# A convolution and attention kernel on eight cores: fc1 lags its norm by nine slots, fc2 shares a bank with the projection, and the convolution transposes x as it came

## The diff under test

fc1 of a tile moves from the slot after its norm to the ninth slot after it, and fc2 to the tenth, where the query part and the projection of the same tile are; fc2 and the projection add up in one PSUM bank, and one operation of VectorE adds bank and bias to x1. The tail becomes ten slots of fc1, fc2, query and projection. The convolution's input is x as it was loaded, of two images at once: the scale of the first norm is applied when the result is added to x1, and its offsets, with the positional term, are added by VectorE as it takes the transposed x out of PSUM. The opening now holds images 0 and 1 up to the convolution of that group, and image 0's result; images 2 and 3 (and the result of image 1) go into the gaps of the first slots. Loads come in the order image 0, image 1, circulant matrices, weights, images 2 and 3. The attention output is mixed and scaled in place in `v_q`. Left out of the diff below are the shared buffers, the renamed views of x1, and the orders of the other three engines, which follow the one shown.

```diff
-LAG_QKV, LAG_FC2, LAG_KEY, LAG_A, LAG_FOLD, LAG_QA = 1, 2, 2, 2, 3, 9
-XN_RING, SPLIT_RING, VQ_RING = LAG_QA + 1, 2, LAG_QA - 1
-O_RING, SQ_RING, OT_RING = 6, 3, 3
+LAG_QKV, LAG_KEY, LAG_A, LAG_FOLD, LAG_QA = 1, 2, 2, 3, 9
+LAG_FC1, LAG_FC2 = LAG_QA, LAG_QA + 1
+XN_RING, SPLIT_RING, VQ_RING = LAG_QA + 1, LAG_FC1 + 1, LAG_QA
...
+SOONER = [0, 0, 1, 1, 1, 2, 2]
+SLOTS = NT + LAG_FC2
...
-KEEP_FIRST, KEEP_LAST, KEEP_LATE = 16, 6, 2
-KEEP = dict(mean=4, var=3, fwd=1, conv=3, back=4)
+KEEP_FIRST, KEEP_LAST = 16, 6
+KEEP = dict(mean=4, var=3, back=1)
...
+BETWEEN = {2: [("setup", 0)], 3: [("setup", 1)], 5: [("setup", 2)], 6: [("setup", 3)], 7: [("setup", 4)],
+           8: stats("in", 2)[0:2], 9: stats("in", 2)[2:4], 10: stats("in", 2)[4:6], 11: stats("in", 2)[6:]}
...
+    steps = kept(stats("in", 0) + gn_steps("in", 0) + stats("in", 1) + gn_steps("in", 1) + [("pet", 0)] + forward(0))
+    for p, part in enumerate(conv_parts(0)):
+        steps += kept([part]) + BETWEEN.get(p, [])
+    for q in range(QUADS):
+        steps += kept([("back", 0, q)]) + [("stats", "mid", 0, q - 1)] * (q > 0)
+    aggr, mean, var, shift = gn_steps("mid", 0)
+    others = stats("in", 3)
+    steps += [("stats", "mid", 0, QUADS - 1), aggr] + others[0:1] + kept([mean]) + others[1:2] + kept([var]) + others[2:4]
...
+FILL_GAPS = tuple(range(12))
+PARTS = [
+    (stats("in", 3)[4:], 1, 0.2),
+    (quads(["back"], 1), 5, 1.2),
+    (stats("mid", 1), 15, 2.6),
+    (gn_steps("in", 2), 5, 3.8),
+    (gn_steps("in", 3), 4, 5.4),
+    ([("pet", 1)], 36, 3.4),
+    (forward(1), 36, 2.4),
+    (gn_steps("mid", 1), 52, 4.4),
+    (conv_parts(1), 69, 0.2),
+    (pairs(1), 72, 3),
+    (stats("mid", 2), 98, 3),
+    (stats("mid", 3), 110, 10.2),
+    (gn_steps("mid", 2), 125, 3.8),
+    (gn_steps("mid", 3), 220, 2.6),
 ]
...
+            def offsets(g):
+                dst = bank_for(("pet", g))
+                pe.wait_ge(s_pe_s, PAIR * (g + 1))
+                i = CONV_GROUPS[g][0]
+                src = pe_s[:, i:i + PAIR, :].rearrange("p i h -> p (i h)")[:, 0:CTOK]
+                pe.transpose(dst[0:CTOK, 0:C], src, ident[0:C, 0:C]).then_inc(s_pet, 1)
+            def conv_fwd(g, j):
+                dst = bank_for(("fwd", g, j))
+                src = x1[:, g, :].rearrange("p (m w) -> p m w", w=S)
                 for k in range(CH):
-                    src = xg[:, place, k].rearrange("p r h -> p (r h)")[:, 0:CTOK]
-                    mm = pe.transpose(dst[0:CTOK, C * k:C * k + C], src, ident[0:C, 0:C])
+                    mm = pe.transpose(dst[0:CTOK, C * k:C * k + C], src[:, :, CH * j + k], ident[0:C, 0:C])
                 mm.then_inc(s_fwd, 1)
...
+            def conv_pair(g, j):
+                dst = bank_for(("pair", g, j))
+                if j == 0:
                     pe.wait_ge(s_conv_out, part_count(g, CONV_PARTS - 1))
                 for k in range(CH):
                     t = PAIR * SECOND * k
-                    mm = pe.transpose(dst[0:C, t:t + CTOK], xt[:, :, WP * i + CH * q + k], ident[0:CTOK, 0:CTOK])
+                    mm = pe.transpose(dst[0:C, t:t + CTOK], xt[:, :, S * g + CH * j + k], ident[0:CTOK, 0:CTOK])
                 mm.then_inc(s_back, 1)
...
                 to_tokens(s)
+                fc1(s - LAG_FC1, 0)
+                fill(0)
                 qkv(s - LAG_QKV, 0)
-                fill(0)
-                fc1(s - LAG_QKV, 0)
                 qkv(s - LAG_QKV, 1)
+                fc2(s - LAG_FC2, 0)
+                qkv(s - LAG_QKV, 2)
                 fill(1)
-                fc2(s - LAG_FC2, 0)
                 fill(2)
                 fc2(s - LAG_FC2, 1)
-                qkv(s - LAG_QKV, 2)
                 fill(3)
+                qkv(s - LAG_QKV, 3)
+                fill(4)
+                fc1(s - LAG_FC1, 1)
                 fc2(s - LAG_FC2, 2)
-                fill(4)
-                fc1(s - LAG_QKV, 1)
-                qkv(s - LAG_QKV, 3)
                 fill(5, 6)
                 to_channels(s)
                 fold_queries(s - LAG_FOLD)
                 for n in queried(s):
                     query(n)
-                fill(7)
-                fc1(s - LAG_QKV, 2)
+                fc1(s - LAG_FC1, 2)
                 for n in queried(s - 1):
                     out_to_channels(n)
+                fill(7)
                 fill(8)
                 attend(s - LAG_A)
                 fill(9)
-                if s < NT - 1:
-                    for n in queried(s - 1):
-                        proj(n)
+                proj(s - LAG_FC2)
                 fill(10, 11)
...
+            for s in range(NT, SLOTS):
+                qkv(s - LAG_QKV, 0)
+                qkv(s - LAG_QKV, 1)
+                fold_queries(s - LAG_FOLD)
+                fc1(s - LAG_FC1, 0)
+                for n in queried(s):
+                    query(n)
+                fc2(s - LAG_FC2, 0)
+                qkv(s - LAG_QKV, 2)
+                fc1(s - LAG_FC1, 1)
+                fc2(s - LAG_FC2, 1)
+                qkv(s - LAG_QKV, 3)
+                for n in queried(s - 1):
                     out_to_channels(n)
-                    if i:
-                        proj(n - 1)
-                proj(n)
+                attend(s - LAG_A)
+                fc1(s - LAG_FC1, 2)
+                fc2(s - LAG_FC2, 2)
+                proj(s - LAG_FC2)
...
+                    dve.tensor_scalar(pe_s[:, i, 0:S], pe_c[:], gn_std[:, i, :], gn_b[norm][:, i, :], ALU.mult, ALU.add).then_inc(s_pe_s, 1)
...
-            def normalise_quad(i, q):
-                place, _ = xg_place(i, q)
-                dve.wait_ge(s_pe_s, i + 1)
-                wait(dve, s_fwd, quad_count(i, q) - XG_RING)
-                dve.scalar_tensor_tensor(out=xg_quad(i, q), in0=quad(i, q), scalar=gn_a["in"][:, i, :], in1=over_columns(pe_s[:, i, :]),
-                                         op0=ALU.mult, op1=ALU.add).then_inc(s_xg[place], 1)
+            def conv_fwd(g, j):
+                dve.wait_ge(s_fwd, fwd_count(g, j))
+                dve.wait_ge(s_pet_out, g + 1)
+                dve.tensor_tensor(xt[:, :, group_cols(g, j)], bank_of["fwd", g, j][0:CTOK, 0:CH * C].rearrange("p (k c) -> p c k", k=CH),
+                                  spread(pe_t[:, g, :], CH), ALU.add).then_inc(s_fwd_out, 1)
...
-            def mid_add(n):
-                if due(n):
-                    dve.wait_ge(s_fc2, HM * (n + 1))
-                    xx = x1[:, image(n), cols(n)]
-                    dve.scalar_tensor_tensor(out=xx, in0=p_out[0:C, 0:TILE], scalar=b_2[:, 0:1], in1=xx,
-                                             op0=ALU.add, op1=ALU.add).then_inc(s_mid, 1)
             def finish(n):
-                dve.wait_ge(s_proj, n + 1)
-                xx = x1[:, image(n), cols(n)]
-                dve.tensor_tensor(xx, proj_bank(n)[0:C, 0:TILE], xx, ALU.add).then_inc(s_fin, 1)
+                if due(n):
+                    dve.wait_ge(s_proj, n + 1)
+                    xx = image_of(image(n))[:, cols(n)]
+                    dve.scalar_tensor_tensor(out=xx, in0=out_bank(n)[0:C, 0:TILE], scalar=b_2[:, 0:1], in1=xx,
+                                             op0=ALU.add, op1=ALU.add).then_inc(s_fin, 1)
...
```

More of the change, by code:

```diff
@@ L127, in quads, with forward, pairs @@
     return [(kind, image, q) for q in range(QUADS) for kind in kinds]
[L130 to L135, removed]
+def forward(group):
+    return [("fwd", group, j) for j in range(FWD_STEPS)]
+def pairs(group):
+    return [("pair", group, j) for j in range(FWD_STEPS)]
 def joined(parts):
     return [step for part in parts for step in part]
-def on_vector(image, q):
-    return q in {0: (0, 4, 5), 1: (0, 2, 4, 6), 2: (0, 2, 4, 6), 3: (0, 1, 2, 3, 4, 5, 6)}[image]
 def conv_parts(group):
@@ L184 @@
[L184 to L207, removed]
@@ L226 @@
+PLACED = sorted(((int(first + every * i), step) for steps, first, every in PARTS for i, step in enumerate(steps)),
                 key=lambda x: x[0])
@@ L333, in root_parts @@
         def root_parts(r, used):
-            home = p_root if r < NT else y_last
-            return [home[0:TOK, 3 * KH * i + used.start:3 * KH * i + used.stop] for i in range(3)]
+            return [p_root[0:TOK, 3 * KH * i + used.start:3 * KH * i + used.stop] for i in range(3)]
         s_ident, s_vecs, s_const, s_circ = sem("s_ident"), sem("s_vecs"), sem("s_const"), [sem("s_circ0"), sem("s_circ1")]
@@ L340, in build @@
         s_memset = sem("s_memset")
-        s_load0 = [sem(f"s_load0_{p}") for p in range(len(PIECES))]
-        s_load = [None] + [sem(f"s_load{i}") for i in range(1, B)]
+        s_load = [[sem(f"s_load{i}_{p}") for p in range(len(PIECES))] for i in range(B)]
         s_store = sem("s_store")
@@ L355, in build @@
         s_hid_hi, s_hid_lo = sem("s_hid_hi"), [sem(f"s_hid_lo{m}") for m in range(HM)]
-        s_oT, s_oT_sb, s_fc1, s_silu, s_fc2, s_mid, s_proj, s_fin = [
-            sem(f"s_{n}") for n in ("oT", "oT_sb", "fc1", "silu", "fc2", "mid", "proj", "fin")]
```

(110 more changed lines are left out.)

556 lines of the change are left out of this document (186 added, 370 removed).

## The program it belongs to

```python
B, C, S, NH, HD, HIDDEN = 32, 96, 56, 8, 12, 384
def _gn(v, G=32, eps=1e-05):                       # v: (32, 96, 56, 56)
    g = v.reshape(B, G, C // G, S, S)
    m = jnp.mean(g, axis=(2, 3, 4), keepdims=True)
    s = jnp.var(g, axis=(2, 3, 4), keepdims=True)
    return ((g - m) / jnp.sqrt(s + eps)).reshape(v.shape)

def L0(x):                                         # depthwise, over the whole circle of rows
    x = x + meta_pe
    x_cat = jnp.concatenate([x, x[:, :, :-1, :]], axis=2)
    return conv(x_cat, weight, groups=C) + bias    # weight: (96, 1, 56, 1)

def L1(x):
    xs = tokens(x)                                 # (B, 3136, 96)
    xn = (xs - mu) / jnp.sqrt(var + 1e-5) * ln_g + ln_b
    mid = jax.nn.silu(xn @ fc1_w + fc1_b) @ fc2_w + fc2_b
    q, k, v = heads(xs @ qkv_w)
    q = q / jnp.linalg.norm(q, axis=-1, keepdims=True)
    k = k / jnp.linalg.norm(k, axis=-1, keepdims=True)
    attn = jnp.einsum('bhld,bhle->bhde', k, v)
    o = 0.5 * v + 1.0 / math.pi * jnp.einsum('bhld,bhde->bhle', q, attn)
    o = o / jnp.linalg.norm(o, axis=-1, keepdims=True)
    return image((o + mid) @ proj_w + proj_b)

x = x + L0(_gn(x))
x = x + L1(_gn(x))
```

## Baseline

| | before |
|---|---|
| median of 3 runs | 387.74 us |
| profiled execution's own time | 389.39 us |
| span of its slowest core (the others) | 387.6 us (378.2 to 385.4) |
| TensorE matmul busy | 352.8 us, 91% |
| VectorE busy | 307.1 us, 79% |
| ScalarE busy | 266.4 us, 69% |
| GpSimd busy | 247.9 us, 64% |
| TensorE on the chain that ended last | 55% of the span |
| DMA | 7.91 MB read, 4.82 MB written |

### Profiler output for the unedited kernel

The page is one execution under the profiler, slowest core; times in us unless marked ns, Lnnn a source line. Parts: engine busy times, 40 slices in busy tenths (PEclk is TensorE's granted clock), DMA queues, the critical chain, the costliest instruction groups (busy, mean ns, idle before and its releaser), DMA issues.

```text
span 387.6 us, 8665 instructions; the slowest of 8 cores (378.2 to 387.6 us)
## 1 busy us (share of the span) xinstructions
PE 352.8 (91%) x2881; PEld 290.1 (75%) x2881; DVE 307.1 (79%) x949; ACT 266.4 (69%) x607; POOL 247.9 (64%) x330
## 2 busy tenths in 40 slices
PE   6686989998998898979999998999999999998985
PEld 2454768876887687868878887888788888886752
DVE  6378477645798899976899999998988888887595
ACT  1368377435888777856878886888788888884152
POOL 0144131003588889875889886888899989988041
PEclk9668999999999999977999999999999999998599
DMA  7998100000000000000000000300000030000016
GB/s 196 228 183 181 31 2 4 2 3 2 0 3 1 1 3 2 0 0 3 0 3 0 3 0 2 125 2 3 1 3 0 3 125 2 2 2 1 2 36 212
DMA packets 3335, 13.26 MB, mean 34 GB/s; under 512 B 1228, under 2 KB 2316, under 8 KB 2604
## 3 DMA queue, kind: packets, MB, share of 16 engines
q1 hardware_dynamic: 3292, 12.72, 13.5%
HBM read 7.91 MB, written 4.82 MB: 33 GB/s over the span
## 4 chain that ended last, share of the span: by engine, by line
PE 55%; DVE 13%; issue 10%; DMA 9%; POOL 6%; ACT 3%; SPq 2%; POOLq 0%; DVEq 0%; ACTq 0%
DMA x<-in_x 9%; PE p_out L772 4%; PE p_out L726 4%; PE p_tok L699 4%; PE p_hid L679 3%; PE p_out L679 3%; PE p_hid L680 3%; PE p_hid L681 3%; PE p_out L680 3%; PE p_out L681 3%; PE p_qkv L679 3%; PE p_qkv L680 3%; PE p_qkv L681 3%; PE p_tok L665 2%; PE p_ch L674 2%
## 5 line engine op out<-in xcount | busy, mean ns | idle before, releaser
L454 POOL TENSOR_TENSOR hid_lo<-hid,hid_hi 128x448 fp32r<-128x448 f32 x55 | 62.2, 1148 | 1.1 <-ACT hid_hi L1275 1.1
L1261 ACT ACTIVATE first<-p_qkv 112x192 f32<-112x192 f32 x112 | 36.7, 328 | 32.2 <-PE p_qkv L681 30.2
L1268 ACT ACTIVATE hid<-p_hid,b 128x448 f32<-128x448 f32 x84 | 53.6, 638 | 7.5 <-PE p_hid L681 4.7
L1275 ACT CAST hid_hi<-hid 128x448 fp32r<-128x448 f32 x84 | 48.2, 575 | 7.4 <-PE p_out L681 6.5
L1402 POOL TENSOR_TENSOR ln_r<-ln_ve,pool_k 112x4 f32<-112x4 f32 x28 | 28.2, 1007 | 27.2 <-DVE ln_ve L990 26.7
L1411 POOL TENSOR_TENSOR xn_lo<-xn,xn_hi 96x448 fp32r<-96x448 f32 x28 | 31.8, 1137 | 11.8 <-ACT xn_hi L1245 11.7
L1006 DVE TENSOR_REDUCE ss<-first 112x32 f32<-112x384 f32 x56 | 30.6, 546 | 9.4 <-ACT first L1262 9.3
L679 PE MATMUL p_qkv<-w_qkv_lo,xn_hi 96*112 96x288 f32 x112 | 35.9, 320 | 0.0
L679 PE MATMUL p_out<-hid_lo,w_2p_hi 128*96 128x448 f32 x84 | 32.7, 389 | 3.3 <-issue 3.3
L1262 ACT COPY first<-p_qkv 112x192 f32<-112x192 f32 x112 | 35.5, 317 | 0.0
L460 POOL TENSOR_TENSOR shared<-shared,y 112x384 f32<-112x384 f32 x27 | 23.4, 873 | 18.3 <-DVE y L1047 18.3
(11 more groups left out here) (204 smaller groups left out, 1015.1 us busy)
## 6 DMA issues: line engine op xcount, KB each, us to landing
x<-in_x SPq DMA_DIRECT2D x3, 1176.0 KB, 19.1
out<-x SPq DMA_DIRECT2D x3, 1176.0 KB, 6.3
shared<-in_circ SPq DMA_DIRECT2D x2, 1176.0 KB
out<-x SPq DMA_DIRECT2D x7, 168.0 KB, 2.6
x<-in_x SPq DMA_DIRECT2D x3, 336.0 KB, 4.5
hid<-in_fc_w SPq DMA_DIRECT2D x2, 144.0 KB, 5.6
const<-in_consts SPq DMA_DIRECT2D x1, 208.0 KB, 5.5
x<-in_x SPq DMA_DIRECT2D x1, 168.0 KB, 6.6
```

What stands on the lines that cost most here:

```text
L454: ops.tensor_tensor(hid_lo[:, m], hid[:, m], hid_hi[:, m].bitcast(F32), ALU.subtract).then_inc(s_hid_lo[m], 1)
L1261: nc.scalar.activation(sqr[:, k, :], src[0:TOK, 0:2 * C], ACT.Square, scale=ROOT_SCALE)
L1268: nc.scalar.activation(hid[:, m], p_hid[:, 0:TILE], ACT.Silu, bias=b_1[:, m:m + 1]).then_inc(s_silu, 1)
L1275: nc.scalar.copy(hid_hi[:, m], hid[:, m]).then_inc(s_hid_hi, 1)
```

## Expected

The prediction took TensorE to bound the slots, with GpSimd close behind, and summed 68 us (opening), 247 us (slots up to the 28th) and 70 us (end) to 385, less about 3: 382 us, range 370 to 394.

## Measured

Run time went up by 7.4%.

The changed kernel takes 415.66 us (median of 4 runs, 413.8 to 418.29) where the kernel before takes 387.98; the ratio is 1.074, with a 95% interval from 1.066 to 1.083. It is 28 us slower. One of the four runs of the kernel before was 16 us slower than the others (404.39 us) and is left out of the ratio; without it the median of that kernel is 387.74 us.

The account below looks back on a forecast made before the run.

Parts of the forecast that it names:

- the two stages of slots together: Slot 0 up to the 28th slot: 9 x 9.6 + 18 x 8.9 = 247 us, where 27 x 9.26 = 250 stood.
- The opening at 68 us: Time before slot 0: eight of twenty convolution parts leave (14 us), so slot 0 begins at 68 us, 17.5 us earlier.
- The price of 1.8 us for a convolution part: TensorE's time for one convolution part, about 1.8 us, from 735 short products between 40 and 80 us.
- Slots 0 to 8 at 9.6 us each: First nine slots: lose fc1 and fc2, take in twelve parts (22 us), transposes and additions of images 2 and 3; 9.6 us each.
- Slots 9 to 26 at 8.9 us each: The 18 later slots: a bank's wait and one VectorE addition a tile are gone, so 8.9 us each.
- The end at 70 us, less 3: 28th slot and tail: 8.9 us, ten slots of 6 us, last store; 70 us against 52, then about 3 us off.
- The subtraction of 3 us for a denser TensorE: New tail: about 3 us taken off the 385 us sum because TensorE would be denser there.
- The way to a slower kernel at 395 us: Twelve parts in slot 5 overload VectorE: first nine slots at 11 us, 13 us more; slower by over 0.3%: chance 0.29.

## Looking back

### Why the prediction of 382 us was wrong

It summed four stages (the opening, slots 0 to 8, slots 9 to 26, and slot 27 with the end), and its direction was wrong: forecast were 382 us and a faster kernel, measured were 415.66 us, 28 us slower.

**The main cause.** The kernel is slower because its pipeline got a longer end without getting shorter slots at its start. From slot 27 to the end the slowest core takes 74.3 us in place of 51.9 (74.2 in place of 47.0 where both are near full clock), and the first nine slots, without fc1 and fc2, take 90.3 in place of 75.5. With the convolution of images 2 and 3 left out altogether, which is more than had moved there, these nine still took 70.8 us. So taking fc1 and fc2 out of them gave less than 5 us there, though that run was at half clock in them, and no run shows how much it is at full clock. In that run a chain from the roots of a tile over GpSimd to the key times value product and back takes 7.3 us a slot, and fc1 and fc2 aren't in it. The convolution that stands there then costs 17 to 20 us. Leaving out fc1 and fc2 of the last nine tiles brought the end to 63.8 us, so these products are at least 10.5 us of its growth; whether the rest is due to the one-tile slots that replace three batches, or to the clock of 0.66 that this run's end had, stays open. Against these 37 us stand 8.9 in the opening and 3.1 in slots 9 to 26.

About 10 of the 25 us between the slowest cores go with half clock: between the fastest core of either kernel only 15.4 us are left.

The forecast had the two stages of slots together at 247 us in place of 250, and they took 261.7: that the slots would take in the convolution and get no longer is the step that failed by most.

**The opening at 68 us** was measured at 76.8 on the slowest core, and at 64.5 and 65.5 on the two cores whose convolution ran at full clock. I had counted the blocks of zeros that leave as time saved, and didn't ask what TensorE's clock would be without them: between 40 and 60 us it was 0.50. With blocks put only into TensorE's waits, slot 0 came at 67 to 69.5 us on all cores and the kernel took 409.95 us. So the opening does get as short as forecast where the clock is full, and the clock was missing, at 8.8 us. Three blocks before each convolution part gave the clock back and took as long themselves, and the kernel before, with as few blocks as the changed one, took 2.2% more.

The price of 1.8 us for a convolution part was wrong too. It is that of a part with its three blocks of zeros (seven took 12.8 us in the kernel before); without blocks twelve took 14.5 us at full clock, 1.2 us each. For the opening, where the blocks leave too, 1.8 us is about right. For the slots it put 22 us where 14.5 stand.

By the Trainium skill ("TensorE: Matmul & The Clock Gate", Terms), the penalty of time at a reduced clock is about that time by the part of the clock that is missing. Cores 1 and 5 of the changed kernel differ by 2 x (0.145 x 412.8 - 0.082 x 393.6) = 55 us at half clock, which by that page is an estimate of 27 us; the trace has 19.2 us between them: 11.3 in the opening, 2.3 in slots 0 to 8, and 5.5 in slots 9 to 26.

**Slots 0 to 8 at 9.6 us each** were measured at 10.0. The size was near by luck, as the parts were 7 us cheaper than counted and the rest dearer, and the comparison was not: I took 9.26 us, the mean over all slots of before, for the slots that these replace, and they had taken 8.39 each, since no query, projection or transposes of the output are in them yet. What I set as 0.3 us more a slot, against that mean, was 1.6 us more.

**Slots 9 to 26 at 8.9 us each** is the term that missed by most: 171.4 us against 160. The same mean is at fault. Before, these slots took 9.69 us, now 9.52. A plain slot there does take 8.8 us, but slots 9 and 10 took 14.6 and 11.4 us at clocks of 0.50 and 0.75 (11.4 and 8.8 on the core that had full clock there), and the slots at an image's end 9.3 to 11.0. The shared bank and the operation saved on VectorE bought little: with fc1 and fc2 back in their old slots, and fc2 and the projection added by two operations again, a plain slot took 8.9 us. TensorE (39.68 of 40 us) and GpSimd (37.46) are the full engines there.

**The end at 70 us, less 3** was measured at 74.3. Six us for each of the ten slots was 0.5 too little. The subtraction of 3 us for a denser TensorE rested on no row.

**The way to a slower kernel at 395 us** named the block of twelve parts and a VectorE that can't work through it. The block is there, and it does cost: slot 5 took 23.1 us. But VectorE was busy for 8.6 us of it rather than being too full, and spreading the parts over three slots left the kernel at 413.0 us.

The four terms missed by 8.8, 3.9, 11.2 and 4.3 us, and the subtraction by 3: 31 us, which is what lies between 382 and the span of 412.8.

### What to carry to other kernels

Work taken out of a pipelined slot makes it shorter only down to the chain that goes from one slot to the next, while the same work put behind the last slot adds to the end (here 10.5 us or more for fc1 and fc2 of nine tiles): find that chain's length before moving a stage by n slots, and price the n slots that come on at the end. Take a stage's mean from that stage's own slots; a mean over all slots hid 8.4 and 9.7 us here behind 9.3. Price a piece of work with the filler that stands before it only where the filler comes along. Filler work that holds the clock was worth its time where the engine waits, and gave back only what it took where the engine was full.

### What the runs showed of the hardware

A TensorE that the profile shows as fully busy can stay at half clock: between 40 and 60 us of core 1 it was busy 20.00 of 20 us with 56x56 products at 0.50. The same products ran at full clock in slot 5 of the same core, as the next line shows, and got through 408 in 14.5 us, where the stretch at half clock got through 286 in 20. I hadn't expected the clock to differ between two stretches that look alike.

```profile
129.90:144.40 14.50, 14.50 (x408) 13.59 (x408) 1.19 (x5) 5.85 (x11) 0.60 (x1) 1.00 0.01 4
```

The two differ in how they began. The block in slot 5 began after the clock had gone up, behind a stretch of qkv products and transposes (4.90 of 4.90 us busy up to 129.9). In the opening the clock of core 1 fell around 30 us, where TensorE was busy for 3.21 us of 4, and the products behind it didn't bring it back before 75 us. Cores 0 and 5 had a wait like it, kept the clock, and ran their twelve parts at 1.00. Core 3 too was at full clock behind it (1.00 from 32 to 38 us), and lost it at 39.5 us, behind a wait among the parts in which it stood still for 2.0 us; core 0 stood still for 0.4 us there. First core 3, then core 0:

```profile
36.00:38.00 2.00, 0.00 (x1) 0.00 (x0) 0.00 (x0) 0.00 (x0) 0.00 (x0) 1.00 0.38 118
...
36.00:38.00 2.00, 1.57 (x30) 1.17 (x27) 0.00 (x0) 0.69 (x2) 0.00 (x0) 1.00 0.85 192
```

To come to such a block at full clock wasn't always enough. With blocks of zeros only in the opening's waits, cores 0 and 3 both came to slot 5's block at 1.00, after 2.40 us busy of 3.6 and 2.31 of 3.5. Core 3 kept the clock, and core 0 lost it within half a us and ran the whole block at half:

```profile
119.60:144.10 24.50, 24.50 (x409) 23.07 (x409) 0.93 (x4) 5.85 (x11) 0.62 (x1) 0.51 0.01 2
...
119.50:134.00 14.50, 14.50 (x409) 13.59 (x408) 0.91 (x4) 5.87 (x11) 0.60 (x1) 1.00 0.01 4
```

What set these two apart no row shows. In both stretches at half clock, 40 to 60 us and this one, TensorE was busy throughout and the clock stayed down to their end. The Trainium skill ("TensorE: Matmul & The Clock Gate", What's actually happening) says that the throttled state is the default and that activity releases it; here being busy throughout wasn't enough to release it. With 3 blocks of 128x512 before each part, 40 to 60 us ran at 1.00.

What half clock costs depends on the stage. The block of parts takes 24.5 us in place of 14.5. Slots 9 and 10 of the changed kernel took 26.0 us on core 1 (0.50 and 0.75) and 20.2 on core 5 (1.00). But slot 7 took 7.3 us at full clock in the changed kernel and 7.3 at half clock without the second convolution: no cost shows there, though the two slots don't hold the same work.
